# A graph layer's gather: one tile in 64 fetched row by row from SyncE instead of by GpSimd

## Chip, cores and metric

One NeuronCore of one Trainium2 chip (trn2). The time is device time in microseconds of one execution. The kernel before takes 4026.32 us (median of three runs).

## What is computed

A message passing layer on a graph of 12,500 nodes with 160 features (64 scalars, 32 vectors of three) and 400,000 edges sorted by their target node, then a residual and a layer norm. Cut to what matters:

```python
h_s = s @ lin1_ws * a * _inv(S_IN)
h_v = jnp.einsum('nci,cd->ndi', v, lin1_wv) * a[:, :, None] * _inv(V_IN)
hid = jax.nn.silu(edge_scalars @ fc_w1 * _inv(R))
w = hid @ fc_w2 * _inv(FC_HID)
es = h_s[edge_src]
ev = h_v[edge_src]
m_s1 = w1 * es * e0
...
agg_s = jax.ops.segment_sum(mid_s, edge_dst, num_segments=n) * inv_nn
agg_v = jax.ops.segment_sum(mid_v, edge_dst, num_segments=n) * inv_nn
o_s = agg_s @ lin2_ws * a * _inv(S_MID)
...
return jnp.concatenate([scalars, gated.reshape(n, 3 * V_OUT)], axis=-1)
...
x = _layernorm(x + _L0_gnn_ref(x, node_vec1, src, dst, edge_attr_4, edge_attr_64, ...), axis=-1)
```

The change concerns `h_s[edge_src]` and `h_v[edge_src]`: for each edge the row of its source node, 160 floats or 640 bytes, is read from a table in HBM.

## The kernel before

A setup block (the first 74 us) writes that table, `m.h` (`h_table`, 12,500 x 160). The edge block then goes over the edges in 3128 tiles of 128. Four tiles (`QT`) are a quad, eight quads (`RING`) a round: 782 quads, 97 rounds (`ROUNDS`) and a rest of six quads. For each quad q:

- GpSimd gathers the rows of its four tiles, one indirect DMA per tile (`gather`, line 713): lane p of tile t takes the row `src[128 t + p]` of the table. The target is `rows`, a ring of eight quads; the semaphore is `rows_loaded[u]` with u = q % 8. Ahead of each second quad GpSimd waits on `tiles_summed` until quad q - 3 has been summed (line 709).
- TensorE (PE) computes the edge weights of the quad after it (`weights`, line 1056, into `psw`), for each second quad the hidden layer (`hidden`), combines the sums of the quad before (`combine`, lines 1075 and 1077), and sums the quad's products over equal targets (`sum_tiles`, line 1064).
- VectorE (DVE) multiplies weights and rows (`products`, `all_products`, lines 559 to 570), when the weights and the rows are there.
- ScalarE (ACT) moves sums from PSUM and stores them to `agg_table` by DMA (`store`, line 781, 32 nodes from a register address), and loads the edge inputs (line 740).

Each engine runs its list in the order written out, without a scheduler; semaphores join them. GpSimd's list is unrolled, SyncE's is a loop over rounds.

Between the quads the finished nodes are worked off, one block of 128 nodes per round. In round R SyncE (SP, `round_of`) waits until the sums of the block are stored (line 639), then until block R - 3 has left the buffers (`node_load`, line 627), and issues four loads: `nag` with the sums (line 616), and `nxr`, `nxs`, `nxv` with the block's inputs (lines 620 to 622). At the end of the round it waits for the normalised block R - 3 (line 633) and stores it (line 634). PE transposes the loaded sums in the sixth quad of the round (`node_turn`, line 1085), a quad that its own list gives it no way around.

Of the kernel before, what the change touches and what calls it, by code (L numbers as in the profile page):

```python
# [8 lines left out]
I32 = mybir.dt.int32  # L9
# [3 lines left out]
ds = bass.ds  # L13

P = 128
N, E = 12500, 400000
S, V, HID = 64, 32, 64
F = S + 3 * V
# [8 lines left out]
TILES = 3128  # L27
EP = TILES * P
QT = 4
QUADS = TILES // QT  # L30
# [3 lines left out]
RING = 8  # L34
ROUNDS = QUADS // RING
REST = QUADS - ROUNDS * RING
GROUP = 2
PRING = 4
QE = QT * P
CH = QE // 2  # L40
# [9 lines left out]
LAST_REAL = REAL - (QUADS - 1) * QT  # L50
# [389 lines left out]
            act.dma_start(m.h[done * P + P:N, :], hrow[0:LASTN, 0, 1, :]).then_inc(s_hout[0], 16)  # L440


def edge_block(nc, io, m):

    with ExitStack() as ctx:
        def sb(name, shape, dt=F32):
            return ctx.enter_context(nc.sbuf_tensor(name, shape, dt))

        def sem(name):
            return ctx.enter_context(nc.semaphore(name))  # L450
# [2 lines left out]
        hid = sb("hid", [P, 2 * CH])  # L453
        idx = sb("idx", [P, 1], I32)
        rows = sb("rows", [P, RING * QT, F])
        prod = sb("prod", [P, PRING, QT, PW])
        sel = sb("sel", [P, PRING, QT, K4, W8])
        tsum = sb("tsum", [P, 2, 512])
# [42 lines left out]
        loads_seen = sem("loads_seen")  # L501
        stores_seen = sem("stores_seen")
        rows_loaded = [sem(f"rows_loaded{u}") for u in range(RING)]
        pad_cleared = sem("pad_cleared")
        hot_ready = sem("hot_ready")
        prod_ready = sem("prod_ready")
# [38 lines left out]
        g_added = sem("g_added")  # L545

        block = ctx.enter_context(nc.Block())

        def weigh(out, w, vec, blocks, frm, axes, n):

# [59 lines left out]
        @block.sync  # L610
        def _(sp):
            miss = sp.value_load(m.misses[0:1, 0:1], min_val=0, max_val=CHECKS * P)

            def node_sums(k, width, bufs, c):
                nodes, r = ds(k * P, width), slice(0, width)
                sp.dma_start(bufs.ag[r, :], m.agg[nodes, :]).then_inc(n_in[c], 16)

            def node_inputs(k, width, bufs, c):
                nodes, r = ds(k * P, width), slice(0, width)
                sp.dma_start(bufs.xr[r, :], io["x"][nodes, :]).then_inc(n_in[c], 16)  # L620
                sp.dma_start(bufs.xs[:, r], io["xT"][0:S, nodes]).then_inc(n_in[c], 16)
                sp.dma_start(bufs.xv[:, r], io["xT"][S:F, nodes]).then_inc(n_in[c], 16)

            def node_load(k, width, bufs, c, free):
                if free:
                    sp.wait_ge(n_res, k)
                sp.sem_inc(loads_seen, 1)
                node_sums(k, width, bufs, c)
                node_inputs(k, width, bufs, c)

            def node_store(k, width, bufs):
                sp.wait_ge(n_norm, k + 1)
                sp.sem_inc(loads_seen, 1)
                sp.dma_start(io["out"][ds(k * P, width), :], bufs.yn[0:width, :]).then_inc(n_out, 16)

            def round_of(R, quads, loading, storing):
                if loading:
                    sp.wait_ge(agg_stored[0], 16 * ((RING // 2) * R + 1))
                    sp.sem_inc(loads_seen, 1)
                    node_load(R - 2, P, main, 0, storing)  # L640
                if quads < RING:
                    sp.wait_ge(prod_ready, SPARE_FREE)
                    sp.sem_inc(loads_seen, 1)
                    node_inputs(NBLK - 2, P, spare[0], 1)
                    node_inputs(NBLK - 1, LASTN, spare[1], 2)
                    sp.wait_ge(agg_stored[1], 16 * (EARLY_QUAD // 2))
                    sp.sem_inc(loads_seen, 1)
                    node_sums(NBLK - 2, P, spare[0], 1)
                if storing and quads == RING:
                    node_store(R - 3, P, main)  # L650

            def load_sources():
                sp.dma_start(m.src[:, SRC_FIRST:TILES], io["srcT"][:, SRC_FIRST:TILES]).then_inc(src_loaded, 16)

            with sp.If(miss == 0):
                load_sources()
                round_of(2, RING, True, False)
                with sp.Fori(3, ROUNDS) as R:
                    round_of(R, RING, True, True)
                round_of(ROUNDS, REST, True, True)  # L660
                for b in range(2):
                    sp.wait_ge(agg_stored[b], 16 * (QUADS // 2))
                sp.sem_inc(loads_seen, 1)
                node_sums(NBLK - 1, LASTN, spare[1], 2)
                node_store(ROUNDS - 3, P, main)
                node_store(ROUNDS - 2, P, late)
                node_store(NBLK - 2, P, spare[0])
                node_store(NBLK - 1, LASTN, spare[1])
                sp.wait_ge(n_out, 16 * NBLK)
            with sp.Else():  # L670
                load_sources()
                sp.wait_ge(g_zero, 1)
                with sp.Fori(0, AGG_ROWS // P) as b:
                    sp.dma_start(m.agg[ds(b * P, P), :], gsum[:]).then_inc(g_cleared, 16)
                sp.wait_ge(g_cleared, 16 * (AGG_ROWS // P))

                def tile(q, u, first):
                    if not first:
                        sp.wait_ge(g_added, 16 * (QT * q + u))
                        sp.sem_inc(loads_seen, 1)  # L680
                    h = S * (u % 2)
                    sp.dma_start(es[0:S, 0:P], io["esP"][h:h + S, ds(q * CH + P * (u // 2), P)]).then_inc(g_es, 16)
                    sp.dma_start(dstrow[:], io["dst"][ds(QT * q + u, 1), :].to_broadcast([P, P])).then_inc(g_dst, 16)

                for u in range(QT):
                    tile(0, u, u == 0)
                with sp.Fori(1, QUADS) as q:
                    for u in range(QT):
                        tile(q, u, False)
                sp.wait_ge(g_added, 16 * TILES)  # L690
                node_load(0, P, main, 0, False)
                with sp.Fori(1, NBLK - 1) as k:
                    node_store(k - 1, P, main)
                    node_load(k, P, main, 0, True)
                node_store(NBLK - 2, P, main)
                node_load(NBLK - 1, LASTN, main, 0, True)
                node_store(NBLK - 1, LASTN, main)
                sp.wait_ge(n_out, 16 * NBLK)


        @block.gpsimd
        def _(pool):
            miss = pool.value_load(m.misses[0:1, 0:1], min_val=0, max_val=CHECKS * P)

            def gather(q, j, summed):

                u = q % RING
                if summed:
                    pool.wait_ge(tiles_summed, summed)
                t = q * QT + j  # L710
                if t == SRC_FIRST:
                    pool.wait_ge(src_loaded, 16)
                nc.gpsimd.indirect_dma_start(  # L713
                    out=rows[:, u * QT + j, :], out_offset=None, in_=m.h,
                    in_offset=bass.IndirectOffsetOnAxis(ap=m.src[:, t:t + 1], axis=0)).then_inc(rows_loaded[u], 16)

            with pool.If(miss == 0):
                for q in range(QUADS):
                    for j in range(QT if q < QUADS - 1 else LAST_REAL):
                        gather(q, j, max(0, q - 2) if j == 0 and q % GROUP == 0 and q >= GROUP else 0)  # L720
            with pool.Else():
                with pool.Fori(0, TILES) as t:
                    pool.wait_ge(g_idx, t + 1)
                    pool.sem_inc(g_seen, 1)
                    nc.gpsimd.indirect_dma_start(
                        out=rows[:, 0, :], out_offset=None, in_=m.h,
                        in_offset=bass.IndirectOffsetOnAxis(ap=idx[:, 0:1], axis=0)).then_inc(g_rows, 16)
                    pool.wait_ge(g_copy, t + 1)
                    pool.sem_inc(g_seen, 1)
                    nc.gpsimd.indirect_dma_start(  # L730
                        out=m.agg, out_offset=bass.IndirectOffsetOnAxis(ap=row[:, 0:1], axis=0),
                        in_=gsum[:], in_offset=None, compute_op=ALU.add).then_inc(g_added, 16)
# [146 lines left out]
        def _(dve):  # L879
# [9 lines left out]
            def products(I, u, tiles=QT):  # L889
# [13 lines left out]
                    nc.vector.memset(rows[:, QT * u + tiles:QT * u + QT, :], 0.0).then_inc(pad_cleared, 1)  # L903
                    dve.wait_ge(pad_cleared, 1)
                dve.wait_ge(w_ready, q + 1)
                dve.wait_ge(rows_loaded[u], 16 * (QT * I + tiles))
                vec = rows[:, QT * u:QT * u + QT, :]
                all_products(prod[:, q % PRING, :, :], psw[b], vec, QT).then_inc(prod_ready, 1)
                if q >= PRING:
                    dve.wait_ge(quad_summed, q - PRING + 1)  # L910
# [347 lines left out]
```

## Time and profile before

| | |
|---|---|
| runs (three) | 4025.01 to 4027.0 us, median 4026.32 us |
| the profiled execution | 4024.4 us |
| its span, first to last instruction | 4022.5 us |
| granted TensorE clock, mean share | 0.992 |
| instructions | 64,588 |

The span is that of the instructions; the execution's own time has 1.9 us around it. All rows and views are of this one execution. GpSimd is called POOL there, SyncE SP; SPq and ACTq are the queues that issue DMAs, with register instructions, semaphores and DMA issues that are not counted as busy. The duration of a DMA's issue is not that of its transfer. "x" gives a count, "<-" reads "written from".

### The profile page before, as it was taken

To read this page: it belongs to the slowest core of one execution; us is meant where nothing else is said; L and a number is where in the kernel's file an instruction comes from. 1 tells how busy PE (TensorE), PEld (TensorE's weight loads), DVE (VectorE), ACT (ScalarE), POOL (GpSimd) and SP (SyncE) were. 2 spreads that over 40 slices of the span, in tenths; PEclk is the share of its full clock that TensorE was granted. 3 is DMA by queue.
4 is the path that set the end of the run, shared out by engine and by line. 5 is a ranking of instruction groups with operands and counts; after the bars stand their busy time and mean duration, and the time that the engine had idled before them with its cause. 6 is when DMAs were issued, how large, how long until landed. Compare 5 with 4: busy or idle time off the path is not lost.

```text
span 4022.5 us, 64588 instructions
## 1 busy us (share of the span) xinstructions
PE 3731.8 (93%) x18658; PEld 1572.2 (39%) x18658; DVE 2434.5 (61%) x7622; ACT 2025.3 (50%) x5178; POOL 2977.5 (74%) x3160
## 2 busy tenths in 40 slices
PE   8899999999999999999999999999999999999998
PEld 6333333333333333433333333333333343333333
DVE  5566666566656666666666666666666666666665
ACT  4445554545454545454545554555555455454544
POOL 3777777777777777777777777777777777777775
PEclk9999999999999999999999999999999999999999
DMA  7544444444444444444444444444444444444443
GB/s 244 174 125 122 125 121 125 122 124 123 124 123 122 121 125 124 125 121 125 122 125 121 125 121 125 122 125 121 126 121 125 120 126 121 125 122 125 121 126 99
DMA packets 384978, 510.60 MB, mean 127 GB/s; under 512 B 69793, under 2 KB 264349, under 8 KB 384257
## 3 DMA queue, kind: packets, MB, share of 16 engines
q0 software_dynamic: 150768, 256.60, 26.1%
q10 hardware_dynamic: 164378, 180.74, 15.1%
q1 hardware_dynamic: 69494, 69.27, 5.9%
q8 instruction: 150, 2.46, 0.3%
q14 instruction: 188, 1.53, 0.1%
HBM read 426.28 MB, written 80.06 MB: 126 GB/s over the span
## 4 chain that ended last, share of the span: by engine, by line
POOL 55%; issue 19%; PE 11%; DMA 7%; DVE 5%; ACT 0%; DVEq 0%; SPq 0%; POOLq 0%; ACTq 0%
POOL rows L713 55%; DMA rows<-h_table,src_cols 7%; PE pst_e L1064 4%; DVE prod L559 4%; PE psw L1056 3%; PE psx L1048 1%; PE psg L1077 1%; PE psg L1075 1%; DVE prod L570 1%; DVE prod L569 1%; PE psx L1100 0%; PE psw L1100 0%; DMA nxv<-in_xT 0%; PE pst_e L1106 0%; DMA agg_table<-aggsb 0%
## 5 line engine op out<-in xcount | busy, mean ns | idle before, releaser
L713 POOL DMA_INDIRECT rows<-h_table,src_cols x3125 | 2963.2, 948 | 1012.0 <-issue 969.1
L559 DVE TENSOR_TENSOR prod<-psw,rows 128x384 f32<-128x384 f32 (+2 forms) x3128 | 1212.8, 450 | 1515.8 <-DMA rows<-h_table,src_cols 1271.3
L1056 PE MATMUL psw<-fc,hid 128*128 128x448 f32 x3128 | 1405.4, 572 | 0.7 <-ACT hid L752 0.7
L762 ACT ACTIVATE aggsb<-psg 32x160 f32<-32x160 f32 x3128 | 923.4, 295 | 562.3 <-PE psg L1077 527.2
L1075 PE MATMUL psg<-tsum,shifts 128*64 128x320 f32 x3126 | 1008.8, 445 | 1.0 <-ACT tsum L786 1.0
L1064 PE MATMUL pst_e<-prod,sel 128*32 128x448 f32 x6256 | 753.6, 553 | 270.9 <-DVE prod L570 267.8
L1077 PE MATMUL psg<-tsum,shifts 128*64 128x288 f32 x3126 | 925.7, 419 | 0.0
L1056 PEld LDWEIGHTS psw<-fc,hid 128*128 128x128 f32 x3128 | 536.4, 191 | 875.0 <-issue 872.7
L1075 PEld LDWEIGHTS psg<-tsum,shifts 128*64 128x64 f32 x3126 | 363.4, 136 | 434.1 <-issue 359.4
L786 ACT ACTIVATE tsum<-pst_e 128x448 f32<-128x448 f32 x782 | 425.5, 544 | 207.8 <-PE pst_e L1064 186.5
L752 ACT ACTIVATE hid<-psx 128x512 f32<-128x512 f32 x391 | 233.8, 598 | 559.1 <-PE psx L1048 558.1
L1077 PEld LDWEIGHTS psg<-tsum,shifts 128*64 128x64 f32 x3126 | 363.5, 136 | 149.4
L1048 PE MATMUL psx<-es,fc 128*128 128x512 f32 x782 | 404.4, 599 | 4.4 <-issue 4.4
L1064 PEld LDWEIGHTS pst_e<-prod,sel 128*32 128x32 f32 x6256 | 123.1, 108 | 681.1 <-DVE prod L570 536.1
L569 DVE TENSOR_TENSOR prod<-psw,rows 128x256 f32<-128x256 f32 x782 | 323.4, 414 | 0.0
L570 DVE TENSOR_TENSOR prod<-psw,rows 128x256 f32<-128x256 f32 x782 | 323.1, 413 | 0.0
L911 DVE TENSOR_TENSOR shifts<-psd,tile_offset 128x256 f32<-128x256 f32 x782 | 322.9, 413 | 0.0
L899 DVE TENSOR_TENSOR sel<-psd,e_cols 128x128 f32<-128x128 f32 x782 | 221.1, 283 | 13.4
L1048 PEld LDWEIGHTS psx<-es,fc 128*128 128x128 f32 x782 | 151.7, 194 | 154.4 <-issue 154.0
L801 ACT ACTIVATE act_s<-psx,a_cols 128x64 f32<-128x64 f32 x95 | 29.9, 314 | 331.8 <-PE psx L1100 331.8
L752 ACT ACT_TABLE_LOAD x94 | 120.6, 1283 | 118.3 <-PE psw L1056 118.3
L1100 PEld LDWEIGHTS psx<-w,turned 128*128 128x128 f32 x960 | 161.2, 190 | 36.2 <-issue 36.2
(151 smaller groups left out, 1297.5 us busy)
## 6 DMA issues: line engine op xcount, KB each, us to landing
es<-in_esP ACTq DMA_DIRECT2D x391, 256.0 KB
agg_table<-aggsb ACTq DMA_DIRECT2D x782, 80.0 KB
rows<-h_table,src_cols POOLq DMA_INDIRECT x3125
nag<-agg_table SPq DMA_DIRECT2D x96, 320.0 KB
h_table<-hrow ACTq DMA_DIRECT2D x24, 320.0 KB, 4.1
nxr<-in_x SPq DMA_DIRECT2D x96, 80.0 KB
out<-yn SPq DMA_DIRECT2D x95, 80.0 KB
xa<-in_xaT SPq DMA_DIRECT2D x24, 256.0 KB, 4.0
```

The source lines that it names most:

```text
L559: return nc.vector.tensor_tensor(out, w_part, ev, ALU.mult)
L569: nc.vector.tensor_tensor(w2, w[:, :, 0:S].rearrange(halves, c=V), vec[:, :, 0:S].rearrange(halves, c=V), ALU.mult)
L570: return nc.vector.tensor_tensor(out[:, :, V * B1A:V * B1A + S], w[:, :, S + 3 * V:WN], vec[:, :, 0:S], ALU.mult)
L713: nc.gpsimd.indirect_dma_start(out=rows[:, u * QT + j, :], out_offset=None, in_=m.h, in_offset=bass.IndirectOffsetOnAxis(ap=m.src[:, t:t + ...
L752: nc.scalar.activation(hid[:], psx[:], ACT.Silu, scale=HID ** -0.5).then_inc(hid_ready, 1)
L762: ins = nc.scalar.activation(aggsb[r, b, :], joined(psg[r, :], k), ACT.Copy)
L786: nc.scalar.activation(tsum[:, b, 0:PW], pst[:, 0:PW], ACT.Copy).then_inc(tsum_copied, 1)
L1048: nc.tensor.matmul(psx[:], m.fc1[:], es[:], start=True, stop=True).then_inc(hid_summed, 1)
L1056: ins = nc.tensor.matmul(psw[b][:, 2 * c:2 * c + 2, 0:WN], hid[:, at:at + P], m.fc2[:].rearrange("p (t w) -> p t w", t=2)[:, :, 0:WN], sta ...
L1064: ins = nc.tensor.matmul(pst[W * j:W * j + W, 0:PW], sel[:, q % PRING, j, :, :], prod[:, q % PRING, j, :], start=True, stop=True, tile_pos ...
L1075: nc.tensor.matmul(psg[0:2 * W, 0:2 * AW].rearrange("p (s c) -> p s c", s=2), shifts[:, q % PRING, h, 0:2, :], low, start=(h == 0), stop=( ...
L1077: ins = nc.tensor.matmul(psg[2 * W:P, 0:HIGH], shifts[:, q % PRING, h, 2:K4, :], sums[:, 0:HIGH], start=(h == 0), stop=(h == before), tile ...
```

## The change

In 46 quads (`SPECIALS`), the last of every second round from round 5 to round 95, GpSimd gathers three tiles instead of four, into a buffer `apart` of two slots and not into `rows`. The fourth tile (`BY_ROW`) of such a quad comes from SyncE in 128 DMAs of one row, 64 in each of two rounds (`SPAN`): rounds 3 and 4 fetch for the quad in round 5, and so on up to rounds 93 and 94. In a round they stand between the node loads and the node store. The 128 node numbers come as a row of `src` into `listed`, one DMA each second round; `fetch` loads 16 of them into registers and issues 16 DMAs, each with its own address and adding 16 to one of eight semaphores. VectorE waits for these eight, takes its third operand from `apart`, and counts `rows_loaded` by a table (`gathered`). The host hands in `src` by tiles as one more array.

```diff
+BY_ROW = 3
+SPAN = 2
+SPECIALS = (ROUNDS - 4) // SPAN
+FETCH = 16
+FETCHES = P // FETCH
...
+def special(q):
+
+    I, u = q // RING, q % RING
+    return SPAN + 3 <= I < ROUNDS and (I - 3) % SPAN == 0 and u == RING - 1
...
+            def fetch(k, v):
+
+                sp.load(nodes[:], listed[0:1, v, FETCH * k:FETCH * k + FETCH])
+                for j in range(FETCH):
+                    at = sp.snap(nodes[j], min_val=0, max_val=N - 1)
+                    r = FETCH * k + j
+                    sp.dma_start(apart[r:r + 1, v, BY_ROW, :], m.h[ds(at, 1), :]).then_inc(row_landed[v][k], 16)
+
-            def round_of(R, quads, loading, storing):
+            def round_of(R, quads, loading, storing, part=None, v=None):
...
+                if part is not None:
+                    for k in range(part * FETCHES // SPAN, (part + 1) * FETCHES // SPAN):
+                        fetch(k, v)
                 if storing and quads == RING:
                     node_store(R - 3, P, main)
 
+            def fetch_special(n, v, i, following):
+
+                sp.wait_ge(list_loaded[v], 16 * i + 16)
+                sp.sem_inc(loads_seen, 1)
+                sp.wait_ge(prod_ready, SPAN * RING * n + (4 - 2 * SPAN) * RING)
+                sp.sem_inc(loads_seen, 1)
+                for part in range(SPAN):
+                    round_of(SPAN * n + part + (3 - SPAN), RING, True, True, part, v)
+                if following:
+                    load_list(n + 2, v)
...
-                with sp.Fori(3, ROUNDS) as R:
-                    round_of(R, RING, True, True)
+                with sp.Fori(0, (SPECIALS - 2) // 2) as i:
+                    fetch_special(2 * i + 1, 1, i, True)
+                    fetch_special(2 * i + 2, 0, i, True)
...
-                    for j in range(QT if q < QUADS - 1 else LAST_REAL):
+                    for j in range(LAST_REAL if q == QUADS - 1 else QT - special(q)):
...
+                if special(q):
+                    n = special_number(q)
+                    for k in range(FETCHES):
+                        dve.wait_ge(row_landed[n % 2][k], 16 * FETCH * ((n + 1) // 2))
+                    vec = apart[:, n % 2, :, :]
```

SyncE's list, one turn of the loop before, from the wait for the stored sums to the store (ISA is a fused register operation):

```order
L626 REGISTER_ALU [waits agg_stored0]
L616 ISA [waits n_res]
L616 DMA nag<-agg_table 128x640
L620 ISA
L620 DMA nxr<-in_x 128x160
L621 REGISTER_ALU
L621 DMA nxs<-in_xT 64x128
L622 ISA
L622 DMA nxv<-in_xT 96x128
L634 ISA [waits n_norm]
L634 DMA out<-yn 128x160
```

The store follows the four loads directly.

The first round of a turn now, from the same wait to the first rows (line 652 stands where 626 stood, 642 to 648 where 616 to 622, and 660 where 634):

```order
L652 REGISTER_ALU [waits agg_stored0]
L642 ISA [waits n_res]
L642 DMA nag<-agg_table 128x640
L646 ISA
L646 DMA nxr<-in_x 128x160
L647 REGISTER_ALU
L647 DMA nxs<-in_xT 64x128
L648 ISA
L648 DMA nxv<-in_xT 96x128
L670 TENSOR_LOAD listed
L672 ISA
L674 DMA apart<-h_table 1x160
```

A register load and the rows have come in behind `nxv`.

And the end of that round, from its last row to the loads of the next:

```order
L672 ISA
L674 DMA apart<-h_table 1x160
L660 ISA [waits n_norm]
L660 DMA out<-yn 128x160
L678 ISA
L642 ISA [waits agg_stored0,n_res]
L642 DMA nag<-agg_table 128x640
L646 ISA
```

Between the last of the four node loads and the node store there are now four register loads and 64 row DMAs, each with a register operation ahead of it; the next round's node loads are behind them. A turn has four rounds instead of one.

GpSimd's list before, for three pairs of quads (each pair has eight gathers, the first of them with the wait):

```order
L713 DMA rows<-h_table,src_cols 128x160 [waits tiles_summed]
L713 DMA rows<-h_table,src_cols 128x160 x7
L713 DMA rows<-h_table,src_cols 128x160 [waits tiles_summed]
L713 DMA rows<-h_table,src_cols 128x160 x7
L713 DMA rows<-h_table,src_cols 128x160 [waits tiles_summed]
```

All go to `rows`.

And now, around the first quad whose fourth tile is left out:

```order
L775 DMA rows<-h_table,src_cols 128x160 [waits tiles_summed]
L775 DMA rows<-h_table,src_cols 128x160 x3
L775 DMA apart<-h_table,src_cols 128x160 x3
L775 DMA rows<-h_table,src_cols 128x160 [waits tiles_summed]
L775 DMA rows<-h_table,src_cols 128x160 x7
```

That pair has seven gathers, three of which go into `apart`; the waits stand where they stood.

## Rows read from the trace of the kernel before

**Rows 1.** The page, its head and part 1: busy time, share, instructions.

```profile
span 4022.5 us, 64588 instructions
...
PE 3731.8 (93%) x18658; PEld 1572.2 (39%) x18658; DVE 2434.5 (61%) x7622; ACT 2025.3 (50%) x5178; POOL 2977.5 (74%) x3160
```

**Rows 2.** The page, part 4: chain that ended last, shares of the span.

```profile
POOL 55%; issue 19%; PE 11%; DMA 7%; DVE 5%; ACT 0%; DVEq 0%; SPq 0%; POOLq 0%; ACTq 0%
```

**Rows 3.** Waits of GpSimd: waiting <- released by, us in total, times, longest.

```profile
POOL rows L713 <- issue: 969.1, 2985, 59.2
POOL rows L713 <- PE pst_e L1064: 42.9, 140, 0.6
```

**Rows 4.** Timeline of GpSimd, 2038 to 2052: start us, us, instruction [idle before].

```profile
2039.32 0.95 POOL L713 DMA_INDIRECT rows<-h_table,src_cols  x1 [0.31 <-PE pst_e L1064]
...
2049.35 0.95 POOL L713 DMA_INDIRECT rows<-h_table,src_cols  x1 [0.30 <-PE pst_e L1064]
```

**Rows 5.** By line: count, duration ns min/median/max, first and last start us.

```profile
L616 SPq DMA_DIRECT2D nag<-agg_table x96: 328/342/361, 177.0 to 3984.1; - x96
...
L616 SPq DMA_DIRECT2D rows<-agg_table x2: 330/342/355, 3999.8 to 4007.7; - x2
...
L620 SPq DMA_DIRECT2D nxr<-in_x x96: 332/333/1126, 177.4 to 3984.5; - x96
...
L620 SPq FUSED_REGOPS  x94: 37/43/47, 215.1 to 3945.5; - x94
...
L620 SPq MOVE nxr<-in_x x94: 29/29/29, 215.2 to 3945.5; - x94
...
L622 SPq DMA_DIRECT2D nxv<-in_xT x96: 417/417/743, 178.5 to 3985.5; - x96
...
L634 SPq FUSED_REGOPS  x94: 65/65/71, 239.5 to 3968.7; - x94
...
L633 SPq EVENT_SEMAPHORE  x98: 17/17/17, 239.4 to 4020.1; - x98
...
L612 SPq TENSOR_LOAD <-misses x1: 480/480/480, 72.5 to 72.5; - x1
...
L769 ACTq TENSOR_LOAD <-window_base x98: 579/1132/1344, 84.7 to 3974.9; - x98
...
L781 ACTq DMA_DIRECT2D agg_table<-aggsb x782: 559/574/1191, 89.9 to 4004.9; - x196
...
L740 ACTq DMA_DIRECT2D es<-in_esP x390: 333/340/390, 75.7 to 3971.4; - x195
```

**Rows 6.** Timeline of PE, 2030 to 2034.

```profile
2030.98 0.60 PE L1085 MATMUL psx<-ident,nag 128*128 128x128 f32 x4
...
2033.37 0.96 PE L1064 MATMUL pst_e<-prod,sel 128*32 128x448 f32 x8 [0.56 <-DVE prod L570]
```

**Rows 7.** Waits of SyncE.

```profile
SPq L633 <- DVE yn L953: 2081.6, 95, 24.1
SPq L639 <- DMA agg_table<-aggsb: 1495.5, 96, 103.1
```

**Rows 8.** Busy us in one round of 40 us, granted clock, DMA share.

```profile
core 0: us, PE busy (x) PEld busy (x) DVE busy (x) ACT busy (x) POOL busy (x), PEclk, DMA share, GB/s
2003.00:2043.00 40.00, 37.15 (x187) 15.41 (x187) 24.35 (x78) 20.58 (x54) 30.31 (x32) 1.00 0.47 123
```

**Rows 9.** Timeline of SyncE, 2019 to 2022.

```profile
2019.44 0.34 SPq L616 DMA_DIRECT2D nag<-agg_table  x1
2019.97 0.33 SPq L620 DMA_DIRECT2D nxr<-in_x  x1
2020.48 0.53 SPq L621 DMA_DIRECT2D nxs<-in_xT  x1
2021.21 0.68 SPq L622 DMA_DIRECT2D nxv<-in_xT  x1
```

**Rows 10.** Waits of DVE.

```profile
DVE prod L559 <- DMA rows<-h_table,src_cols: 1271.3, 652, 6.5
```

More of the change, by code:

```diff
@@ L440, in _, with special_number @@
             act.dma_start(m.h[done * P + P:N, :], hrow[0:LASTN, 0, 1, :]).then_inc(s_hout[0], 16)
+def special(q):
+    I, u = q // RING, q % RING
+    return SPAN + 3 <= I < ROUNDS and (I - 3) % SPAN == 0 and u == RING - 1
+def special_number(q):
+    return (q // RING - 3) // SPAN
 def edge_block(nc, io, m):
@@ L455, in edge_block @@
         rows = sb("rows", [P, RING * QT, F])
+        apart = sb("apart", [P, 2, QT, F])
+        listed = sb("listed", [1, 2, P], I32)
         prod = sb("prod", [P, PRING, QT, PW])
@@ L503, in edge_block @@
         rows_loaded = [sem(f"rows_loaded{u}") for u in range(RING)]
+        row_landed = [[sem(f"row_landed{v}{k}") for k in range(FETCHES)] for v in range(2)]
+        list_loaded = [sem(f"list_loaded{v}") for v in range(2)]
         pad_cleared = sem("pad_cleared")
@@ L547, in edge_block @@
         block = ctx.enter_context(nc.Block())
+        gathered = {}
+        counts = [0] * RING
+        for q in range(QUADS):
+            counts[q % RING] += 16 * (LAST_REAL if q == QUADS - 1 else QT - special(q))
+            gathered[q] = counts[q % RING]
         def weigh(out, w, vec, blocks, frm, axes, n):
@@ L634, in node_store, with load_list @@
                 sp.dma_start(io["out"][ds(k * P, width), :], bufs.yn[0:width, :]).then_inc(n_out, 16)
-            def round_of(R, quads, loading, storing):
+            nodes = [sp.alloc_register(f"node{j}") for j in range(FETCH)]
+            def load_list(n, v):
+                sp.dma_start(listed[0:1, v, :], io["src"][ds((n * SPAN + 3) * (RING * QT) + RING * QT - 1, 1), :]).then_inc(list_loaded[v], 16)
+            def fetch(k, v):
[5 more added lines that the diff above has]
+            def round_of(R, quads, loading, storing, part=None, v=None):
                 if loading:
@@ L656, in _ @@
                 load_sources()
+                load_list(1, 1)
+                load_list(2, 0)
                 round_of(2, RING, True, False)
-                with sp.Fori(3, ROUNDS) as R:
+                with sp.Fori(0, (SPECIALS - 2) // 2) as i:
+                    fetch_special(2 * i + 1, 1, i, True)
+                    fetch_special(2 * i + 2, 0, i, True)
+                for n in range((SPECIALS - 2) // 2 * 2 + 1, SPECIALS + 1):
+                    fetch_special(n, n % 2, (n - 1) // 2, n + 2 <= SPECIALS)
+                for R in range(SPAN * SPECIALS + 3, ROUNDS):
                     round_of(R, RING, True, True)
@@ L712, in gather @@
                     pool.wait_ge(src_loaded, 16)
+                to = apart[:, special_number(q) % 2, j, :] if special(q) else rows[:, u * QT + j, :]
                 nc.gpsimd.indirect_dma_start(
-                    out=rows[:, u * QT + j, :], out_offset=None, in_=m.h,
+                    out=to, out_offset=None, in_=m.h,
                     in_offset=bass.IndirectOffsetOnAxis(ap=m.src[:, t:t + 1], axis=0)).then_inc(rows_loaded[u], 16)
@@ L905, in products @@
                 dve.wait_ge(w_ready, q + 1)
-                dve.wait_ge(rows_loaded[u], 16 * (QT * I + tiles))
-                vec = rows[:, QT * u:QT * u + QT, :]
+                dve.wait_ge(rows_loaded[u], gathered[q])
+                if special(q):
[3 more added lines that the diff above has]
+                    vec = apart[:, n % 2, :, :]
+                else:
+                    vec = rows[:, QT * u:QT * u + QT, :]
                 all_products(prod[:, q % PRING, :, :], psw[b], vec, QT).then_inc(prod_ready, 1)
@@ L1240 @@
         "x": x, "xT": xT, "xaT": xq[0:P], "aT": a.reshape(NBLK, P).T, "aP": strided(a[:, :whole]).reshape(CHUNKED, P).T, "xzT": xz.reshape(V, chunks, CB, P).transpose(2, 0, 1, 3).reshape(CB * V, chunks * P),
-        "srcT": src.reshape(TILES, P).T, "dstT": dst.reshape(TILES, P).T, "dst": dst.reshape(TILES, P),
+        "srcT": src.reshape(TILES, P).T, "src": src.reshape(TILES, P), "dstT": dst.reshape(TILES, P).T, "dst": dst.reshape(TILES, P),
         "tile_base": dst.reshape(TILES, P)[:, 0:1].T,
```

## Prediction

> **What bounds the kernel now.** I read the page first, then the waits of GpSimd and of SyncE, then one round of eight quads in the timeline.
>
> The page gives a span of 4022.5 us with PE busy for 93% of it, DVE 61%, ACT 50%, GpSimd (POOL) 74% [rows 1]. PE's number is not the bound: the chain of work that ended last is 55% GpSimd's gathers and 19% issue, the pauses between them; PE has 11% [rows 2]. GpSimd's waits say it plainly: its idle time of 1012 us is made of 2985 pauses that nothing outside explains and 140 put down to PE with 0.6 us at most [rows 3]. In the timeline a gather starts every 1.254 us: eight of them, from 2039.32 to 2049.35, take 10.03 us [rows 4]. 32 gathers make a round, 32 x 1.254 = 40.1 us, and that is the pace of everything: SyncE's load of the node sums first starts at 177.0 and for the 96th time at 3984.1, which is 40.07 us per round [rows 5].
>
> The gather at 2039.32 opens a pair of quads and is the one that the view puts down to PE. By the code it waits for the sums of the quad three before it, the matmuls at 2033.37, which end at 2034.33 [rows 4, 6]: 5.0 us earlier. The wait is met long before; the 0.31 us before that gather is its usual pause. So GpSimd runs free, and the others follow it.
>
> SyncE, the engine that gets the work, is nearly empty. It waited 2081.6 us for a normalised node block (95 times) and 1495.5 us for stored sums (96 times, one of 103.1 us at the start) [rows 7]. Per round that is 21.9 + (1495.5 - 103.1) / 95 = 21.9 + 14.7 = **36.6 us free**.
>
> **What the change removes.** 46 quads (SPECIALS) lose their fourth gather: 46 x 1.254 = 57.7 us of GpSimd's time, of 3125 gathers. Does it come through? Its next wait is reached 1.25 us earlier, against the slack of 5.0 us. PE is busy 37.15 us of 40 [rows 8]; over two rounds it needs 74.3 of the 78.9 us that would be left. DVE's eight added waits sit on one instruction in 16 quads, on an engine that is idle for 39% of the span, and their semaphores are raised rounds ahead: nothing. The 57.7 us would come through whole, if SyncE keeps up.
>
> **What the change adds.** In rounds 3 to 94, 92 of them, SyncE issues 64 DMAs of one row and four loads of 16 registers, between the node loads and the node store. It all lies on one in-order queue.
>
> *One row.* The nearest row is the load of x for the nodes: same queue, address in a register, 640 B runs, 0.333 us at the median [rows 5]. From the load ahead of it (2019.44) it starts 0.53 us later while that load takes 0.34 [rows 9]: 0.19 us pass around a DMA, in which a fused register operation of 0.043, a move of 0.029 and decoding fall. Here the fused operation has three steps, as the store's has with 0.065 [rows 5]: 0.02 more. One row costs 0.333 + 0.19 + 0.02 = **0.54 us**, 64 of them 34.6 us.
>
> That takes for granted that one row costs as much to issue as 128. The trace speaks for it: the loads of 84 and of 128 partitions of the node sums at the end took 0.330 and 0.355, a difference of 0.025 for 44 rows (against the median of 0.342, 0.012) [rows 5]. Drawn on from 0.012, a single row saves 0.035: 0.30. Upwards, the load of 96 rows takes 0.417 at the median and that of 64 took 0.53 [rows 5, 9], and ScalarE's store of 4 x 32 rows with a register address takes 0.574 [rows 5]. Downwards nothing excludes that most of the 0.333 goes into describing rows or into feeding 16 engines; the least that an instruction of this queue takes is the semaphore's 0.017 [rows 5]. Unknown from 0.02 to 0.574; I take 0.333, from the row it is nearest to.
>
> *One load of 16 registers.* ScalarE's load of eight takes 1.132 us at the median, SyncE's load of one 0.480 [rows 5]. Bounds: 0.48, and 1.132 + 8 x (1.132 - 0.480) / 7 = 1.88. I take 1.13 and 0.05 for the gap: 4 x 1.18 = 4.7 us.
>
> The list's own load each second round, the waits ahead and the larger loop: 0.3 us.
>
> *The sum.* 34.6 + 4.7 + 0.3 = 39.6 us into 36.6 us free: SyncE overruns by **3.0 us per round**. SyncE then never waits, and its length is the round's: the node loads of the next round stand behind the 64 rows and the store. PE takes them at 2030.98, with nothing to pass it by, 9.1 us after the issue of the last (2021.21 + 0.68) [rows 6, 9]; landing takes some 3 to 4 us of that, so 5 us of overrun are swallowed once. Then 92 x 3.0 - 5 = 271 us come on top, and GpSimd's 57.7 us vanish in its waits. Against the profiled execution's 4024.4: 4295; the median of the runs is 1.9 us over it, so **4297 us**.
>
> The rule of the Trainium skill that speaks against this change is on the register loads. The row has 1.132 us for eight, 0.14 per register [rows 5]. Runtime: NRT & Kernel Launch, section Instruction fetch mechanics, puts bulk register loads (from HBM) at about 200 ns per register; an estimate from that page is 3.2 us per list, 12.8 us a round in place of 4.7, an overrun of 11.1 and some 5040 us. The same section says that a taken branch beyond the two pages held costs a fetch; the new loop body of about 800 instructions would pay that 22 times.
>
> **The rivals.**
>
> *SyncE fits (faster).* Free are 36.6 - 0.6 = 36.0 us once the rounds are shorter; less 5.0 for lists and rest, that is 0.484 us per row, so a DMA of one row of 0.27 or less. Then the whole 57.7 us come: 4026.3 - 57.7 = **3969 us**. For it: a single row is an extreme of a shape that no row here has, and 0.06 us are all that is missing. Against it: issue time hardly followed the number of rows.
>
> *A one-row DMA costs as the store does (far slower).* The four-part store is the one DMA in the loop that isn't spread as the others, and pays 0.574 against 0.340 on the same queue [rows 5]. Then a row is 0.78 us, the fetch 55.2 us, the overrun 18.6: 4026.3 + 92 x 18.6 - 5 = **5733 us**. DMA: Bandwidth & Descriptors, in the section on why a DMA raises its semaphore by 16, says that a DMA of SyncE or ScalarE uses as many engines as divide its outer dimension and that the sequencer adds the rest of the 16 itself; by that rule one row pays the most of this. Against it: 84 rows, which 16 does not divide either, were not dearer.
>
> *It balances (same).* With 0.484 to 0.50 us per row, or with 5888 small transfers delaying the gathers' landings until the slack of 5.0 us is gone, gain and loss meet within 8 us: **4026 us**. DVE already waits 1271 us for gathers in all [rows 10], so a later landing has something to bite on; but DMA engines are busy 0.47 of the time [rows 8], and 640 B rows add little.
>
> **How the numbers follow.** SyncE overruns by a few us: 0.50. SyncE fits: 0.33. Dear as the store: 0.08. Balance: 0.09. The likeliest case's own range comes from the bounds: with 0.333 per DMA and 0.48 per list a round overruns by 0.4 us, which is 4058; with 0.417 and 1.13 by 8.5 us, 4803. The stated range joins the faster case to it: 3962 to 4810; outside stay the store's price and the tail of the first, some 0.08 each. Faster by over 0.2% (8 us, about what a measurement of this kernel can tell from no change): 0.33. Within: 0.09. Slower: 0.50 + 0.08 = 0.58.
>
> **What would show it.** SyncE's starts from one row's DMA to the next: 0.54 us (below 0.48: the faster case; 0.78: the store's). Its list loads: 1.1 us. Its waits for the normalised block and for stored sums: near zero in total, where 3577 us stand now. From one load of node sums to the next: 43 us in rounds 3 to 94, 40 in the last two. GpSimd's waits on PE: hundreds of us, several us long each, and PE's first transposes of a node block held by a DMA. If instead SyncE still waits some 2 us or more per round and two rounds take 78.9 us, I am wrong at the price of one row.

## The result

The changed kernel takes **3969.28 us** (median of six runs, 3967.23 to 3970.57), the kernel before 4026.66 us: ratio 0.9858, 95% interval 0.9845 to 0.9871. It is faster by 57.4 us; 46 gathers of 1.254 us are 57.7. The rival "SyncE fits" had said 3969 us; my forecast of 4297 was wrong.

The profile after: the page's head, its busy line, the queue of SyncE, the chain that ended last and the gathers.

```profile
span 3966.1 us, 82790 instructions
...
PE 3714.6 (94%) x18658; PEld 1566.2 (39%) x18658; DVE 2434.2 (61%) x7622; ACT 2025.3 (51%) x5178; POOL 2933.9 (74%) x3114
...
q1 hardware_dynamic: 81362, 73.09, 6.4%
...
POOL 59%; issue 20%; PE 10%; DMA 4%; DVE 4%; ACT 0%; SPq 0%; DVEq 0%; POOLq 0%; ACTq 0%
...
L775 POOL DMA_INDIRECT rows<-h_table,src_cols x2941 | 2788.8, 948 | 956.4 <-issue 930.4
```

The bound is where it was: the chain is GpSimd's gathers and the pauses between them [rows 2], and SyncE has 0% of it. SyncE's queue q1 had 69,494 packets and has 11,868 more: two for each of the 5888 row DMAs and for each of the 46 lists. A row's data are thus one packet, on one DMA engine, and the other packet raises the semaphore.

SyncE's waits, in the view of who waited for whom [rows 7]:

```profile
SPq L679 <- DMA agg_table<-aggsb: 356.7, 85, 101.7
SPq L659 <- DVE yn L1021: 55.5, 3, 22.7
```

They fell from 3577 us to 412, of which 101.7 is the start. By the list of SyncE's instructions between 1000 and 3000 us, it waits 1.9 us in a round of 39.45. It is nearly full, but it fits: the prediction had named two rounds of 78.9 us and waits of some 2 us per round as the sign that its price of one row was wrong, and that is what came. GpSimd's waits [rows 3]:

```profile
POOL rows L775 <- issue: 930.4, 2856, 59.4
POOL apart L775 <- issue: 42.1, 138, 0.3
POOL rows L775 <- PE pst_e L1132: 25.9, 85, 0.3
```

But for 59.4 us ahead of its first gather, as in the kernel before, none is longer than its usual pause of 0.3 us: nothing holds GpSimd up. One round on SyncE in the timeline (start, duration; rows that follow each other are merged) [rows 9]:

```profile
1994.42 0.41 SPq L648 DMA_DIRECT2D nxv<-in_xT  x1
1996.54 31.26 SPq L674 DMA_DIRECT2D apart<-h_table  x64
2027.98 0.39 SPq L660 DMA_DIRECT2D out<-yn  x1
2028.70 0.25 SPq L666 DMA_DIRECT2D listed<-in_src  x1
2033.49 0.36 SPq L642 DMA_DIRECT2D nag<-agg_table  x1
```

The 64 rows with the last three of their four list loads take from 1996.54 to 2027.80, 31.3 us; the store of the node block follows, the next list, and then SyncE waits until 2033.49 before the next loads. By line (count, ns min/median/max) [rows 5]:

```profile
L674 SPq DMA_DIRECT2D apart<-h_table x5888: 224/226/448, 218.5 to 3843.0; - x197
...
L670 SPq TENSOR_LOAD <-listed x368: 1158/1239/1745, 217.2 to 3835.3; - x184
...
L672 SPq FUSED_REGOPS  x5888: 44/44/50, 218.4 to 3842.9; - x197
```

The DMA of one row takes **0.226 us** where I had put 0.333. From one such start to the next the median is 0.418 us (mean 0.434 between 1000 and 3000 us): 0.226 and the same 0.19 around it. A list takes 1.239 us; I had put 1.13.

GpSimd around a relieved quad: three gathers into `apart`, and the next quad's first stands where the fourth would have stood, still 1.25 us after the one before.

```profile
2047.20 0.95 POOL L775 DMA_INDIRECT apart<-h_table,src_cols  x1 [0.30 <-issue]
2048.45 0.95 POOL L775 DMA_INDIRECT apart<-h_table,src_cols  x1 [0.30 <-issue]
2049.71 0.95 POOL L775 DMA_INDIRECT apart<-h_table,src_cols  x1 [0.30 <-issue]
2050.96 0.96 POOL L775 DMA_INDIRECT rows<-h_table,src_cols  x1 [0.30 <-issue]
```

And the busy times of 2000 us (PE, PE's loads, DVE, ACT, POOL; clock, DMA share, GB/s) [rows 8]: PE 0.944 of the time, DMA engines 0.48.

```profile
1000.00:3000.00 2000.00, 1887.83 (x9486) 782.76 (x9485) 1235.53 (x3903) 1035.18 (x2637) 1513.04 (x1597) 1.00 0.48 126
```

### The profile page after: what moved, and what is told of

It reads as the page before. It is cut to its first block, busy times and chain, and to the rows that moved or that the text cites. A ratio compares the mean times of both kernels' runs of the same rounds, so it can differ in the third digit from the quotient of the medians.

```text
span 3966.1 us, 82790 instructions
## 1 busy us (share of the span) xinstructions
PE 3714.6 (94%) x18658; PEld 1566.2 (39%) x18658; DVE 2434.2 (61%) x7622; ACT 2025.3 (51%) x5178; POOL 2933.9 (74%) x3114
## 4 chain that ended last, share of the span: by engine, by line
POOL 59%; issue 20%; PE 10%; DMA 4%; DVE 4%; ACT 0%; SPq 0%; DVEq 0%; POOLq 0%; ACTq 0%
POOL rows L775 56%; DMA rows<-h_table,src_cols 4%; PE pst_e L1132 3%; PE psw L1124 3%; POOL apart L775 3%; DVE prod L585 3%; PE psx L1116 1%; PE psg L1145 1%; PE psg L1143 1%; DVE prod L596 1%; DVE prod L595 1%; PE psw L1168 0%; PE psx L1168 0%; DVE shifts L979 0%; DMA nxv<-in_xT 0%
## 5 line engine op out<-in xcount | busy, mean ns | idle before, releaser
L775 POOL DMA_INDIRECT rows<-h_table,src_cols x2941 | 2788.8, 948 | 956.4 <-issue 930.4
L585 DVE TENSOR_TENSOR prod<-psw,rows 128x384 f32<-128x384 f32 (+2 forms) x2944 | 1141.3, 450 | 1380.3 <-DMA rows<-h_table,src_cols 1214.7
L595 DVE TENSOR_TENSOR prod<-psw,rows 128x256 f32<-128x256 f32 x736 | 304.2, 413 | 0.0
L596 DVE TENSOR_TENSOR prod<-psw,rows 128x256 f32<-128x256 f32 x736 | 304.0, 413 | 0.0
```

The source lines that it names most:

```text
L585: return nc.vector.tensor_tensor(out, w_part, ev, ALU.mult)
L595: nc.vector.tensor_tensor(w2, w[:, :, 0:S].rearrange(halves, c=V), vec[:, :, 0:S].rearrange(halves, c=V), ALU.mult)
L596: return nc.vector.tensor_tensor(out[:, :, V * B1A:V * B1A + S], w[:, :, S + 3 * V:WN], vec[:, :, 0:S], ALU.mult)
L775: nc.gpsimd.indirect_dma_start(out=to, out_offset=None, in_=m.h, in_offset=bass.IndirectOffsetOnAxis(ap=m.src[:, t:t + 1], axis=0)).then_i ...
```

## Experiments

Theory A says that GpSimd's gathers are the pace, and SyncE's rows are wholly hidden, because one costs 0.42 us. Rival B says that the rows also crowd the others. The second question is why the price was so far below the nearest row's, and the third how much further such relief goes. Each run is measured against the kernel before on its own chip. The expectations give times on the scale of the first chip, where that kernel took 4026.66 us; on the chips of the experiments it took 4017 to 4019 us, so ratios are what is compared.

**No fetch at all.**

```diff
-                if part is not None:
-                    for k in range(part * FETCHES // SPAN, (part + 1) * FETCHES // SPAN):
-                        fetch(k, v)
...
-                    for k in range(FETCHES):
-                        dve.wait_ge(row_landed[n % 2][k], 16 * FETCH * ((n + 1) // 2))
```

> SyncE issues no row DMA at all and VectorE doesn't wait for any; the fourth tile of the 46 quads is left out (zeros). Theory A, the 64 rows of a round are wholly hidden: 3969 us, as the changed kernel. Rival B, the rows cost the others something by crowding (gathers that land later, ScalarE's DMA issues held up): below 3961 us.

Measured: 3958.28 us against 4016.78 on that chip, ratio 0.9855 (0.9839 to 0.9871). The change as it is has 0.9858, and 0.9859 and 0.9853 on two further chips (below). 3958 us is under the 3961 that rival B names, but on this chip's scale theory A's 3969 is 3959 and B's bound 3951. The 5888 DMAs, their register loads and VectorE's waits cost nothing that can be measured; the intervals of this run and the next leave room for 4 to 6 us.

**Both fetch.**

```diff
+        beside = sb("beside", [P, 2, F])
...
-                    sp.dma_start(apart[r:r + 1, v, BY_ROW, :], m.h[ds(at, 1), :]).then_inc(row_landed[v][k], 16)
+                    sp.dma_start(beside[r:r + 1, v, :], m.h[ds(at, 1), :]).then_inc(row_landed[v][k], 16)
...
-                    for j in range(LAST_REAL if q == QUADS - 1 else QT - special(q)):
+                    for j in range(LAST_REAL if q == QUADS - 1 else QT):
```

> GpSimd gathers all four tiles again, and SyncE fetches its 128 rows all the same, into a tile that nobody reads; VectorE still waits for them. Theory A: the gain is GpSimd's gathers alone, so 4026 us, as before the change. Rival B: above 4034 us.

Measured: 4017.34 us, ratio 1.0003 (0.9993 to 1.0013). Rival B falls on both sides: the work of SyncE alone costs nothing, the gathers alone bring everything.

**Each row in 16 pieces.**

```diff
-                    sp.dma_start(apart[r:r + 1, v, BY_ROW, :], m.h[ds(at, 1), :]).then_inc(row_landed[v][k], 16)
+                    sp.dma_start(apart[r:r + 1, v, BY_ROW, 0:160].rearrange("p (a b) -> p a b", a=16)[:, :, 0:9], m.h[ds(at, 1), 0:160].rearrange("p (a b) -> p a b", a=16)[:, :, 0:9]).then_inc(row_landed[v][k], 16)
```

> Each row DMA is cut into 16 pieces of 9 floats, so that it is spread as a DMA of 128 rows is; one value in ten of the row is left out. Theory C, the issue price is that of the spread and my forecast's mechanism was sound: the DMA takes 0.33 us and the start to start distance is 0.52, the fetch is 38.8 us, the round 42.3 us, 4230 us in all, and SyncE's waits go to zero. Rival D, a DMA of one row is cheap for another reason (any shape with one partition): 0.23 us and 3969 us.

Measured: 5418.82 us, ratio 1.349 (1.3467 to 1.3512). Rival D is out, and C had the direction but not the size: it said 0.33 us and 4230 us in all, the DMA took 0.507 us, start to start 0.697. The chain of the page and two lines of the waits:

```profile
SPq 77%; issue 17%; POOL 2%; PE 1%; DMA 0%; DVE 0%; ACT 0%; POOLq 0%; ACTq 0%; DVEq 0%
```

```profile
PEld psx L1154 <- DMA nxv<-in_xT: 1554.7, 92, 20.7
POOL rows L775 <- PE pst_e L1133: 1494.2, 111, 20.9
```

This is the course that my forecast had described, at another price: SyncE is 77% of the chain, PE waits 92 times for the last of the node loads, which stand behind 64 rows, and GpSimd's gathers wait for PE. SyncE's own waits are gone but for the first and the last two rounds. The list of its instructions adds up, by mean steps between 1000 and 3000 us: rows 64 x 0.730 = 46.7 us, lists 4.2, node loads and the store 2.3, and 1.8 for the rest with the turn of the loop, 55.0 us a round; 92 x (55.0 - 40.07) = 1374 of the 1402 us measured. PE's granted clock was 0.85 here against 0.996, but PE has 1% of the chain.

**Eight forms of one row.** The groups of 16 rows take 1, 2, 4, 5, 8, 16, 17 and 32 pieces, each at its own line, as in the diff above with the number changed.

> The eight groups of 16 rows have eight forms, at lines 675 to 689: a row as 1, 2, 4, 5, 8, 16, 17 and 32 pieces (the last value of a piece left out). Theory C, the number of DMA engines used sets the price (1, 2, 4, 5, 8, 16, 1 and 16 for these): 17 pieces cost as little as 1, about 0.23 us, and 16 and 32 pieces the same 0.33. Rival E, the number of pieces sets it: 17 like 16, and 32 the dearest. Rival F, the increments that the issuer adds for engines not used cost as well: a minimum or a flat price in between, as in the store of 4 x 32 rows with 0.574.

Issue times by line, in the order of these numbers:

```profile
L675 SPq DMA_DIRECT2D apart<-h_table x736: 224/228/421, 220.3 to 5421.8; - x184
...
L677 SPq DMA_DIRECT2D apart<-h_table x736: 562/562/1087, 228.4 to 5435.6; - x184
...
L679 SPq DMA_DIRECT2D apart<-h_table x736: 576/577/978, 242.8 to 5449.5; - x184
...
L681 SPq DMA_DIRECT2D apart<-h_table x736: 659/661/775, 256.9 to 5464.8; - x184
...
L683 SPq DMA_DIRECT2D apart<-h_table x736: 628/629/1183, 275.7 to 5482.5; - x184
...
L685 SPq DMA_DIRECT2D apart<-h_table x736: 506/507/1518, 290.6 to 5495.8; - x184
...
L687 SPq DMA_DIRECT2D apart<-h_table x736: 563/564/689, 303.0 to 5509.7; - x184
...
L689 SPq DMA_DIRECT2D apart<-h_table x736: 506/507/553, 317.3 to 5522.5; - x184
```

None of the three holds as stated. Two pieces already take 0.562 us against 0.228 for the whole row, and 16 and 32 take less than 2 to 8. 17 pieces, which theory C put at 0.23, take 0.564. So it is neither the number of pieces nor the engines: the jump is between a row that is one run and any that has a further dimension. Why five and eight pieces are the dearest stays open. The kernel took 5635 us for it (one run).

**Many rows, whole.** The same question without the further dimension: 1, 2, 4, 16, 17, 64, 100 and 128 rows of 16 floats per DMA, while GpSimd gathers every tile.

```diff
+                    if k == 0:
+                        sp.dma_start(beside[0:1, v, 0, j, :], m.h[ds(at, 1), 0:16]).then_inc(row_landed[v][k], 16)
...
+                    elif k == 4:
+                        sp.dma_start(beside[0:17, v, 4, j, :], m.h[ds(at, 17), 0:16]).then_inc(row_landed[v][k], 16)
```

> GpSimd gathers everything; the 128 DMAs of SyncE read 1, 2, 4, 16, 17, 64, 100 and 128 whole rows (16 floats of each, one DMA form per line, 676 to 690) into a tile that nobody reads. Theory C2, engines used set the price in the two-dimensional form (1, 2, 4, 16, 1, 16, 10, 16 of them): 17 costs as little as 1 (0.23 us), 16 to 128 cost 0.33. Theory G, the single run alone is cheap, because nothing has to be stepped through: 1 costs 0.23, all others at least 0.33, 17 too. Theory E, rows count: rising from 1 to 128.

```profile
L676 SPq DMA_DIRECT2D beside<-h_table x736: 224/228/527, 217.9 to 3821.3; - x184
...
L678 SPq DMA_DIRECT2D beside<-h_table x736: 232/237/628, 223.2 to 3826.3; - x184
...
L680 SPq DMA_DIRECT2D beside<-h_table x736: 252/256/987, 229.0 to 3832.0; - x184
...
L682 SPq DMA_DIRECT2D beside<-h_table x736: 316/369/1855, 234.9 to 3839.4; - x184
...
L684 SPq DMA_DIRECT2D beside<-h_table x736: 229/246/586, 257.6 to 3862.8; - x184
...
L686 SPq DMA_DIRECT2D beside<-h_table x736: 472/546/1738, 263.3 to 3873.2; - x184
...
L688 SPq DMA_DIRECT2D beside<-h_table x736: 287/291/754, 274.6 to 3880.1; - x184
...
L690 SPq DMA_DIRECT2D beside<-h_table x736: 332/381/1779, 281.4 to 3888.7; - x184
```

The whole kernel took 4016.8 us (4018.62 before; one run), so this is again free. Theory E falls with the order of the prices, and theory G: 17 rows take 0.246 us, hardly more than the 0.228 of one, and less than the 0.256 of four. The number of rows is not the price; what fits best is the number of engines that the DMA is spread over. By the Trainium skill (DMA: Bandwidth & Descriptors, Why a DMA increments its semaphore by 16 and not by 1) that is the largest number up to 16 that divides the outer dimension: 1, 2, 4, 16, 1, 16, 10 and 16. In that order of engines the least times are 0.224 (one), 0.229 (17 rows, one), 0.232 (two), 0.252 (four), 0.287 (ten) and 0.316 to 0.332 (sixteen). The packets agree with the rule:

```profile
q1 hardware_dynamic: 362514, 85.13, 10.5%
```

The kernel before has 69,494 packets on this queue and the 46 lists 92. With a packet per row and one per engine, the 736 DMAs of each form add 736 x (332 + 66) = 292,928, and the sum is 362,514. The same sum gives the 171,154 packets of the run with eight forms and the 258,002 of the run with 16 pieces. C2 had put 16 to 128 rows at one price of 0.33; 100 rows are under it. And the engines are not all of it: 64 rows took 0.472 at the least, like the 64-row load of the kernel before with its 0.53, and that kernel's load of 96 rows takes 0.417 [rows 5, 9], though the rule gives sixteen engines for both as for 128 rows. Why stays open.

**How far relief pays.** GpSimd leaves out a tile in each second quad, 368 in all, with nothing in its place.

```diff
-    return SPAN + 3 <= I < ROUNDS and (I - 3) % SPAN == 0 and u == RING - 1
+    return 5 <= I < ROUNDS and u % 2 == 1
```

> GpSimd leaves out one tile in every second quad from round 5 on (368 tiles), with no fetch at all: how far relief of GpSimd pays. If nothing else is near, 368 x 1.254 = 461 us less, 3565 us. I expect PE to take over: its busy time of 37.15 us a round is then the round, and 92 rounds of 37.3 instead of 40.07 give about 3770 us, with SyncE and GpSimd waiting for it.

Measured: 3727.69 us (one run). The page's busy line and chain, and GpSimd's wait:

```profile
PE 3685.4 (99%) x18658; PEld 1564.4 (42%) x18658; DVE 2428.4 (65%) x7623; ACT 2025.3 (54%) x5178; POOL 2622.3 (70%) x2792
...
PE 92%; POOL 3%; issue 1%; DMA 0%; DVE 0%; ACT 0%; SPq 0%; POOLq 0%; ACTq 0%; DVEq 0%
```

```profile
POOL rows L772 <- PE pst_e L1128: 208.0, 133, 2.2
```

PE took over, as I expected; I had put the time at some 3770 us and a round at 37.3. PE is busy for 99% and is 92% of the chain, and a relieved round takes 36.9 us from one load of node sums to the next. So relief of GpSimd is worth 40.07 - 36.9 = 3.2 us a round at most, some 2.5 gathers; the change takes half a gather per round.

**The changed kernel as a measure.**

> The changed kernel again, as the measure for the next one on the same chip: 0.986 of the kernel before.

3962.08 us (3960.21 to 3963.2) against 4018.62, ratio 0.9859 (0.9844 to 0.9874).

**72 rows a round.** SyncE's program is written out instead of a loop; 52 quads are relieved, with three buffers. In part, against the changed kernel:

```diff
-SPAN = 2
-SPECIALS = (ROUNDS - 4) // SPAN
-FETCH = 16
...
+PER = 72
+FETCH = 24
...
+SPECIALS = (ROUNDS - 4) * PER // P
...
+def special_quad(n):
+
+    return (3 + -(-P * (n + 1) // PER)) * RING + RING - 1
```

> SyncE fetches 72 rows a round instead of 64, with three list loads of 24 registers, its program written out instead of a loop; 52 quads are relieved instead of 46, three buffers. Theory A (SyncE had 3.0 us a round free, a row costs 0.42): the round's work on SyncE is 30.2 + 4 + 3.5 = 38 us, it still fits, and the time falls by 6 x 1.254 = 7.5 us more, ratio 0.984. Rival: SyncE is full already once the waits for its node block are counted (a list load of 24 registers above 2 us, or late node loads); then no gain over the changed kernel, or a loss.

Measured: 3957.03 us (3955.2 to 3963.23), ratio 0.9852 (0.9838 to 0.9865). The median is 5 us under the changed kernel's on the same chip, but the ranges overlap, and the interval holds theory A's 0.984 as well as the changed kernel's 0.9859: the time alone does not tell a gain from none. The chain, SyncE's waits, and its list loads of up to 24 registers:

```profile
POOL 36%; SPq 32%; issue 22%; PE 4%; DMA 2%; DVE 1%; ACT 0%; POOLq 0%; DVEq 0%; ACTq 0%
```

```profile
SPq L707 <- DMA agg_table<-aggsb: 165.1, 6, 102.1
```

```profile
L691 SPq TENSOR_LOAD <-listed x312: 687/1672/2106, 216.8 to 3859.0; - x156
```

SyncE now has a third of the chain, and it no longer waits between the first and the last two rounds: six waits in all, 102.1 us of them the first. The row cost 0.418 us as before, but the list load took 1.672 where I reckoned some 1.3, and 39.4 us a round were full. That is the edge.

**ScalarE takes 16 rows.** As the last one, with PER = 80, of which SyncE has 64.

```diff
+            def own_rows(R, u):
+
+                first = ((R - 2) * PER // FETCH - 1) * FETCH
+                n = first // P
...
+                    act.load(own[:], listed[0:1, n % LISTS, first % P:first % P + FETCH])
+                    return
+                for j in range(4 * (u - 4), 4 * (u - 4) + 4):
+                    at = act.snap(own[j], min_val=0, max_val=N - 1)
+                    r = first % P + j
+                    act.dma_start(apart[r:r + 1, n % SLOTS3, BY_ROW, :], m.h[ds(at, 1), :]).then_inc(row_landed[n % SLOTS3][r // (P // FETCHES)], 16)
```

Its measure:

> The changed kernel once more, as the measure for the next one on the same chip: 0.986 of the kernel before.

3959.53 us against 4017.42, ratio 0.9853 (0.984 to 0.9866).

> SyncE keeps its 64 rows a round, and ScalarE fetches 16 more, four behind its stores in each of the last four quads of a round, with one load of 16 registers; 58 quads are relieved instead of 46, three buffers. Theory A (GpSimd is still the bound, ScalarE idles for half of the span, 5 us of slack stand before GpSimd's wait): 12 x 1.254 = 15 us less than the changed kernel, ratio 0.982. Rival: ScalarE stands in the loop of each quad (PE waits for its copies), so four issues of 0.42 us and the load of some 1.2 us come out late there, and the time is the changed kernel's or more.

Measured: 4026.29 us, ratio 1.0014 (1.0001 to 1.0027), 67 us over the changed kernel on that chip though GpSimd had 12 gathers less. The rival holds. The row's issue time is as on SyncE:

```profile
L855 ACTq TENSOR_LOAD <-listed x92: 1195/1438/1679, 220.6 to 3877.6; - x92
...
L860 ACTq DMA_DIRECT2D apart<-h_table x1472: 227/234/421, 225.7 to 3897.8; - x184
```

but the chain and the waits say who pays:

```profile
PE 26%; ACTq 23%; ACT 17%; issue 16%; DMA 9%; POOL 6%; DVE 0%; SPq 0%; POOLq 0%; DVEq 0%
```

```profile
PEld psw L1159 <- ACT hid L827: 359.2, 270, 2.6
...
DVE rstd L1054 <- ACT rstd L902: 318.6, 92, 5.3
...
PEld psg L1178 <- ACT tsum L881: 266.9, 338, 1.8
...
PE psw L1159 <- ACT hid L827: 148.4, 131, 1.8
...
POOL rows L788 <- PE pst_e L1167: 105.0, 72, 3.4
```

PE's weight loads waited 359.2 us and its matmuls 148.4 us for the hidden layer's activation (in the kernel before 2.3 and 0.7), weight loads 266.9 us for copied sums (65.7), VectorE 318.6 us for the square root (6.7), and GpSimd 105.0 us for PE, 3.4 at the longest. ScalarE with its DMA issues is now 40% of the chain. Of GpSimd's 105.0 us, 72 usual pauses of 0.3 us are 22; the 83 left match the 82 lost against theory A, 67 + 15. So four issues and a list of 1.438 us, on an engine that others wait for in every quad, use up GpSimd's slack of 5 us, 72 times in all. PE was slower too, 3763.1 us busy at a granted clock of 0.985 against 3709.9 at 0.998; its share of the loss is not separated.

## Why the prediction was wrong

- **The bound** was read rightly: GpSimd's pace of 1.254 us per gather, with the waits ahead of it met. Both experiments on the two halves bear it out.
- **What the change removes**, 57.7 us with nothing late next: right, 57.4 measured. The slack of 5.0 us carried one gather less; VectorE's eight waits and the crowding of DMA engines cost nothing that the first two experiments could tell.
- **What it adds: the term "One row" failed.** "0.333 + 0.19 + 0.02 = 0.54 us" was 0.418. The 0.02 for a longer register operation did not come: it took 0.044 us (the line L672 above), not 0.065. But 0.107 us of the miss lie in the DMA itself, 0.226 instead of 0.333; the step that failed is "That takes for granted that one row costs as much to issue as 128". I had put the range at 0.02 to 0.574 and drawn a line through 84 and 128 rows, which gave 0.30 for a single one. But those two differ little in what the price mostly goes with in the runs, the number of DMA engines used (14 and 16 by the rule above): 0.224 us for one and 0.332 for the sixteen of 128 rows, but 0.229 for 17 rows on one. The price at which SyncE still fits was 0.27, and 0.226 is under it.
- **The list loads** were 1.24 instead of 1.13, 0.4 us a round. The estimate of 3.2 us per list, by the Trainium skill's Runtime: NRT & Kernel Launch, Instruction fetch mechanics, was far off; its figure is for loads from HBM, and the list lies in SBUF. The turn of the loop, to which I had given part of 0.3 us, took 2.5 to 3.2 us in 21 of its 22 times (below), 0.7 us a round.
- **The sum** with the measured terms: 64 rows by their mean step of 0.434 are 27.8 us, four lists with their gaps 5.2, the turn of the loop 0.7, the rest 0.3: 34.0 us into the 36.0 that are free, 2.0 left. SyncE waited 1.9 us a round.
- **What an overrun does** was right in its course (the run with 16 pieces), and only there: SyncE without waits, PE held by the node loads, GpSimd by PE.
- **The chances**: 0.33 stood on what came, 0.58 on slower. The slack between both cases was 0.06 us in a price that no row showed; I leaned on the nearest rows as if their spread was the uncertainty. The range held 3969 only because it reached down to that rival.

## What to carry to other kernels

An engine whose own work sets the pace can be relieved by another that waits anyway, as long as that one's whole list, with the loads and stores that stand behind the added work, fits into the period; here 36.6 us of waits took 34 us of single-row DMAs and their lists at no cost. Where the verdict hangs on a price that no row shows, ask what sets it (engines, dimensions, runs) before drawing a line through sizes that share it. And idle time is not room: ScalarE was idle half of the time, and 16 rows on it cost 67 us, because others wait for it in each quad.

## What the runs showed of the hardware

- Issue time of a DMA on SyncE with a register address, two dimensions: 0.224 us at the least with one row, 0.229 with 17, 0.287 with 100, 0.332 with 128. 64 rows are outside this order: 0.472.
- A third dimension costs far more than rows do: 0.562 us for a row in two pieces, 0.661 in five, 0.507 in sixteen, against 0.228 whole.
- Register loads from SBUF, medians: 0.48 us for one register, 1.13 for eight (ScalarE), 1.24 for 16 (0.98 in the run with 16 pieces, 1.44 on ScalarE), 1.67 for up to 24.
- A loop body of 877 instructions pays at its turn; the one before has 22. SyncE's instruction list (start ns, duration ns) has, before and after:

```
before 1924302 45 COMPARE_BRANCH L658, next 1924479
after  1949990 54 COMPARE_BRANCH L714, next 1952484
after  2107899 54 COMPARE_BRANCH L714, next 2110470
after  3213341 54 COMPARE_BRANCH L714, next 3216531
after  3687355 48 COMPARE_BRANCH L714, next 3687460
```

  From the branch to the next instruction it is 0.18 us before and 2.5 to 3.2 now, 21 times; the last, which leaves the loop, takes 0.1. The Trainium skill (Runtime: NRT & Kernel Launch, Instruction fetch mechanics) says that a taken branch whose target isn't in the two pages held has to fetch the target page first; the trace agrees in that only the taken branches of the long body pause. Here this was hidden in SyncE's waits.
- 5888 DMAs of one packet of data each, with the DMA engines busy 0.48 of the time, delayed nothing that could be measured.
